# Eighteen instead of sixteen places in the attention layers' ring of gathered rows

## The edit

The ring has 18 places instead of 16. The two new ones are 1,024 columns of TA behind the part that the scores use, and the array that holds the vectors `a_src` and `a_dst`, which become halves of one array `a_both`. The loops over groups are unrolled 18 times instead of 16: 5 turns and 14 groups behind them, where there were 6 turns and 8 groups.

```diff
--- before.py
+++ after.py
@@ -29,7 +29,7 @@
 F_SRC, F_DST, F_TYPE, F_W, F_C = 0, 1, 2, 3, 6
 D_SRC, D_DST, D_C = 0, 1, 2
 GT = 8
-RR = 16
+RR = 18
 RS = 4
 LR = 4
 PACK = 4
@@ -177,8 +177,8 @@
         gamma = sb("gamma", [P, D])
         beta = sb("beta", [P, D])
         kern = sb("kern", [P, D])
-        a_src = sb("a_src", [P, NL, D])
-        a_dst = sb("a_dst", [P, NL, D])
+        a_both = sb("a_both", [P, 2, NL, D])
+        a_src, a_dst = a_both[:, 0], a_both[:, 1]
         b3 = sb("b3", [P, NL, D])
         firsts_i = sb("firsts_i", [P, 3, 3], I32)
         firsts = sb("firsts", [P, 3, 3])
@@ -331,8 +331,9 @@
         def three_places(t, at=0):
             return [t[:, at + i * GT * D:at + (i + 1) * GT * D].rearrange("p (j d) -> p j d", d=D) for i in range(3)]
         rows_in = ([row_ring[:, 0], row_ring[:, 1]] + three_places(flat(AGG)) + three_places(flat(X)) + three_places(flat(H))
-                   + three_places(recf, ring_at) + [t[:, at:at + GT * D].rearrange("p (j d) -> p j d", d=D) for t, at in ((words_t, 0), (col_f, P))])
-        assert len(rows_in) == RR and 3 * GT <= NB and P + GT * D <= NTB
+                   + three_places(recf, ring_at) + [t[:, at:at + GT * D].rearrange("p (j d) -> p j d", d=D) for t, at in (
+                       (words_t, 0), (col_f, P), (flat(TA), 2 * GT * P), (a_both[:].rearrange("p q l d -> p (q l d)"), 0))])
+        assert len(rows_in) == RR and 3 * GT <= NB and P + GT * D <= NTB and 2 * GT * P + GT * D <= NB * D and GT <= 2 * NL
 
         lo_ring = [t[:, o:o + GT * P].bitcast(BF16) for t, o in
                    ((flat(TB), 1024), (flat(TB), 1024 + GT * P), (flat(TA), 0), (flat(TA), GT * P))]
```

## What the kernel has to compute

```python
def _gat_layer(x, src, dst, ea, W, We, a_src, a_dst, a_edge, b, n):
    h = x @ W
    e = ea @ We
    s = (h @ a_src)[src] + (h @ a_dst)[dst] + e @ a_edge
    s = jax.nn.leaky_relu(s, 0.2)
    smax = jax.ops.segment_max(s, dst, num_segments=n)
    ex = jnp.exp(s - smax[dst])
    denom = jax.ops.segment_sum(ex, dst, num_segments=n)
    alpha = ex / denom[dst]
    return jax.ops.segment_sum(h[src] * alpha[:, None], dst, num_segments=n) + b
```

## Where the time went without the edit

| | before |
|---|---|
| median of 3 runs | 11874.83 us (11856.76 to 11875.83) |
| the profiled execution, its own time | 11874.76 us |
| its span | 11872.6 us |
| TensorE matmuls, busy | 9003.4 us (76%) |
| GpSimd, busy | 7562.1 us (64%) |
| VectorE, busy | 5066.0 us (43%) |
| chain that ended last | POOL 45%, PE 22%, issue 18%, DMA 7% |

### Its profile

The page is one execution under the profiler, slowest core; times in us unless marked ns, Lnnn a source line. Parts: engine busy times, 40 slices in busy tenths (PEclk is TensorE's granted clock), DMA queues, the critical chain, the costliest instruction groups (busy, mean ns, idle before and its releaser), DMA issues.

```text
span 11872.6 us, 231631 instructions
## 1 busy us (share of the span) xinstructions
PE 9003.4 (76%) x69500; PEld 8245.0 (69%) x69512; DVE 5066.0 (43%) x16205; ACT 1103.0 (9%) x4214; POOL 7562.1 (64%) x7201
## 2 busy tenths in 40 slices
PE   6666666664788889886879767977797779767976
PEld 5555555543788778886879667966696669666966
DVE  8655555555444435313172227222732273227322
ACT  0000000000133560000000000000000000000000
POOL 0588888887677667400067766775677667765776
PEclk6555555555899999998855555555555555555555
DMA  1233333332233441454661126111611161116111
GB/s 62 57 63 65 64 64 64 64 65 53 81 113 130 160 165 60 144 217 172 219 221 54 53 63 222 54 53 41 233 52 52 43 231 52 52 45 229 53 53 54
DMA packets 516694, 1184.93 MB, mean 100 GB/s; under 512 B 162552, under 2 KB 290723, under 8 KB 498578
## 3 DMA queue, kind: packets, MB, share of 16 engines
q1 hardware_dynamic: 281062, 797.91, 21.1%
q0 software_dynamic: 230240, 372.03, 12.2%
q10 hardware_dynamic: 5056, 10.16, 0.2%
HBM read 1026.39 MB, written 151.41 MB: 99 GB/s over the span
## 4 chain that ended last, share of the span: by engine, by line
POOL 45%; PE 22%; issue 18%; DMA 7%; DVE 6%; DVEq 2%; ACT 1%; POOLq 0%; ACTq 0%; SPq 0%
POOL AGG L773 7%; POOL rec_b L748 7%; POOL rec_dst L748 7%; POOL row_ring L773 6%; PE ps L983 6%; POOL X L773 5%; POOL REC L773 4%; POOL H L773 4%; PE ps L934 4%; PE ps L962 3%; DMA TB<-lo_d 2%; DMA TA<-lo_d 2%; PE ps L960 2%; POOL col_f L773 2%; DMA rec_dst<-rec_ring,pos_ring 2%
## 5 line engine op out<-in xcount | busy, mean ns | idle before, releaser
L932 PEld LDWEIGHTS ps<-ones_f,dw_ring 128*128 128x128 f32 x8320 | 2253.0, 331 | 944.5 <-issue 944.4
L1348 DVE TENSOR_SCALAR dw_ring<-col_f,t_lo,t_alpha 128x128 f32<-128x128 f32 x4160 | 1139.8, 366 | 3283.5 <-PE ps L934 3280.2
L932 PE MATMUL ps<-ones_f,dw_ring 128*128 128x1 f32 x8320 | 1813.5, 287 | 853.8 <-DMA X<-table,idx_ring 171.0
L773 POOL DMA_INDIRECT row_ring<-table,idx_ring x528 | 518.1, 981 | 1480.2 <-DMA table<-TA 1162.9
L748 POOL DMA_INDIRECT rec_b<-rec_ring,pos_ring x800 | 1008.7, 1261 | 566.5 <-DVE pos_ring L1276 323.0
L853 PE MATMUL ps<-row_ring,dw_ring 125*128 125x150 f32 x1600 | 682.7, 529 | 880.0 <-ACT bkt_seen L630 867.5
L748 POOL DMA_INDIRECT rec_dst<-rec_ring,pos_ring x800 | 1010.2, 1263 | 243.9 <-issue 236.6
L853 PEld LDWEIGHTS ps<-row_ring,dw_ring 125*128 125x128 f32 x1600 | 430.5, 330 | 904.1 <-ACT bkt_seen L630 891.5
L773 POOL DMA_INDIRECT H<-table,idx_ring x768 | 753.0, 981 | 467.9 <-issue 231.7
L773 POOL DMA_INDIRECT AGG<-table,idx_ring x792 | 783.7, 990 | 241.4 <-issue 241.4
L773 POOL DMA_INDIRECT X<-table,idx_ring x792 | 781.5, 987 | 241.4 <-issue 241.4
(11 more groups left out here) (432 smaller groups left out, 18860.4 us busy)
## 6 DMA issues: line engine op xcount, KB each, us to landing
REC<-adj SPq DMA_DIRECT2D x125, 1600.0 KB, 6.2
TB<-lo_d SPq DMA_DIRECT2D x265, 512.0 KB
TA<-lo_d SPq DMA_DIRECT2D x260, 512.0 KB
adj<-REC SPq DMA_DIRECT2D x125, 960.0 KB
TA<-rows_f SPq DMA_DIRECT2D x200, 500.0 KB, 5.0
TA<-rows_h SPq DMA_DIRECT2D x200, 250.0 KB, 5.4
rec_b<-rec_ring,pos_ring POOLq DMA_INDIRECT x800, 3.0
rec_dst<-rec_ring,pos_ring POOLq DMA_INDIRECT x800, 2.8
```

Source lines behind the costliest of these rows:

```text
L773: pool.indirect_dma_start(rows_in[place][:, j, :], None, tab, bass.IndirectOffsetOnAxis(ap=idx_ring[:, place, j:j + 1], axis=0)).then_inc( ...
L932: nc.tensor.matmul(psf[:, bass.ds(blocks[j] + W_SUM, 1)], dw_ring[:, u % 2, j, :], ones_f[:, 0:1], start=False, stop=False, skip_group_che ...
L1348: last = V.tensor_scalar(dw_ring[:, u % 2, j, :], col_f[:, 0:P], t_lo[:, tl], t_alpha[:, tl], ALU.is_equal, ALU.mult)
```

## Timing with the edit

Faster: a run takes 0.81% less time than it did.

The changed kernel took 11778.89 us (median; 11767.53 to 11779.94, 4 runs), the kernel before 11875.33 us beside it (11856.76 to 11888.95). The ratio is 0.9919, 95% interval 0.9906 to 0.9931: 96 us less. The profiled execution took 11778.23 us, with a span of 11776.1 us where it was 11872.6 us.

What follows compares the result with a forecast made beforehand. The prediction took GpSimd's gathers to bound the attention layers: five layers at 20.0 us saved give 11874.8 - 100 = 11775 us, with a few us a layer allowed for losses. It forecast 11776 us, 11755 to 11812 us 8 times in 10.

Steps and rivals of the forecast that it cites:

- GpSimd bounds an attention layer's weighted sum: In each attention layer's sum, GpSimd gathers 88 groups at 10.07 us each; TensorE needs only 6.7 us a group with stock.
- two groups a layer were gathered in GpSimd's idle time: Before each layer's refill: two groups move into idle time, leaving 86; each layer ends 20.0 us sooner, five give 100 us.
- The two groups fit into the idle time: Before the refill: two groups take 20 to 24 us of GpSimd's idle time, whose shortest reading is 49.70 us.
- The way to slower that the prediction named: Early gathers hold up scores or scans by over 20 us every layer; at 25 us, 11900 us; slower had chance 0.03.
- A few us a layer were allowed for contention and loop edges: Scores and scans: shared DMA engines, busy VectorE and ScalarE's extra index copies cost a few us; longer loop bodies add little.

## Afterwards

### Why the prediction was right

Forecast were 11776 us, between 11755 and 11812 us; 11778.89 us were measured.

**GpSimd bounds an attention layer's weighted sum, and a group of eight gathers costs it 10.0 us.** This step held. While gathered rows are at hand (the stock), TensorE takes 6.7 us for a group; once its stock is used up it goes at GpSimd's pace, 240 gathers in 300 us before the change and 241 after it. With 18 places and loops as in the changed kernel but only 16 groups gathered ahead of the sum, the kernel took 1.0005 times the time of before (0.9995 to 1.0014). So the deeper ring during the sum and the other unrolling together bring nothing that can be measured. The Trainium skill, "Perfetto Trace Analysis", section "What "DMA-bound" means", puts a kernel down as bound by the issuing engine where that engine's track is solid with DMA slices, and says that such a slice is the generation of descriptors and not the movement of data. The trace agrees: in those 300 us GpSimd issues without a gap above 0.31 us (its slices fill 227 us of them), while the DMA engines are busy for 0.18 of the time before the change and 0.21 after it. That the slices are the generation of descriptors, the trace doesn't show.

**The main cause: two groups a layer were gathered in GpSimd's idle time, while VectorE and TensorE ended the scores and the scans.** The refill is the part of the sum in which GpSimd gathers the groups that were not fetched ahead: 88 before the change, 86 after it. GpSimd had sat idle for 49.7 to 55.3 us before each refill; after the change it is 25.8 to 36.0 us. The stretch from the refill's start to the division by the weights' sums, right behind the layer's last product, shrank by 21.7 us a layer, 108.5 us in all; all other stretches together grew by 12.1 us, which leaves the 96 us. The forecast had 20.0 us and 100 us. The term was mis-sized by 8.5 us: in the third layer the mean cycle of a gather also fell from 1.260 to 1.258 us (885.6 us by 703, 864.0 us by 687), which is 1.5 us on 687 gathers beside the 20.2 us of the 16 taken out. With 18 places and 16 groups ahead the five stretches were already 3.0 us shorter than before the change; these are traces of one execution each, and what made the rest of the 8.5 us wasn't tried. The size differs with the step: with 14 groups instead of 16 in stock the same stretch was 92.3 us longer, with 20 instead of 18 it was 94.6 us shorter, so two groups were worth 92 to 109 us.

**The two groups fit into the idle time and slow the scores by about 1 us a layer.** That they fit was the forecast, and it held. From the first gather of a layer to its refill five layers took 1196.3 us against 1200.8 us. These windows of the kernel before lie in the scores of the third layer, the first with gathers beside them and the second when GpSimd had stopped (us, busy by engine with counts, clock, DMA share, GB/s):

```profile
8340.00:8500.00 160.00, 120.61 (x4032) 114.52 (x4032) 135.96 (x336) 17.67 (x84) 127.49 (x107) 0.50 0.94 317
8505.00:8520.00 15.00, 11.71 (x398) 11.13 (x396) 12.84 (x33) 1.47 (x7) 0.34 (x1) 0.50 0.75 257
```

The same distances from the first gather in the changed kernel, which still gathers in the second:

```profile
8301.00:8461.00 160.00, 120.25 (x4025) 114.19 (x4022) 138.09 (x337) 17.70 (x84) 125.68 (x113) 0.50 0.95 321
8466.00:8481.00 15.00, 11.11 (x376) 10.51 (x372) 12.76 (x31) 1.26 (x6) 11.65 (x12) 0.50 0.79 278
```

TensorE gets through 25.2 records a us beside gathers in either kernel (4032 and 4025 in 160 us). In the last 15 us it is 25.1 beside gathers and 26.5 without them, so the gathers do slow the end of the scores, by about 1 us of 15. The run with 18 places and 16 groups ahead points the same way: from first gather to refill it took 1191.9 us over the five layers, 4.4 us less than with 18 ahead. As the kernel before took 1200.8 us with 16 ahead, differences of this size are not clear of noise. The way to slower that the prediction named, early gathers that cost the scores over 20 us a layer, did not come about.

**A few us a layer were allowed for contention and loop edges.** About as much was lost, but elsewhere, and this step failed in its cause. Between the division and the next layer's first gather, four stretches took 12.6 us more, which the sum of the forecast had at nothing. There GpSimd is idle and TensorE multiplies the layer's rows with its weights. In the kernel before, the granted clock rose to full speed (2.4 GHz) in two of these stretches, for about 10 us in one and 14 us in the other (0.91 in the 5 us ahead of the second window below); these are its products by `w_mid` in the first of them:

```profile
9465.98 1.13 PE L908 MATMUL ps<-w_mid,xt_ring 128*128 128x128 f32 x8 [0.77 <-DVEq L1375]
...
9468.31 1.13 PE L908 MATMUL ps<-w_mid,xt_ring 128*128 128x128 f32 x8 [0.77 <-ACT xt_ring L655]
```

In the changed kernel the clock stayed at half (1.2 GHz) in the same place:

```profile
9404.59 2.05 PE L909 MATMUL ps<-w_mid,xt_ring 128*128 128x128 f32 x8 [0.77 <-DVEq L1376]
...
9408.26 2.05 PE L909 MATMUL ps<-w_mid,xt_ring 128*128 128x128 f32 x8 [0.77 <-DVEq L1376]
```

Windows of the kernel before in those two stretches, with the granted clock as the first number behind the last engine:

```profile
9466.00:9476.00 10.00, 6.38 (x47) 5.35 (x47) 5.81 (x9) 2.02 (x4) 0.00 (x0) 1.00 0.01 2
10668.00:10678.00 10.00, 5.49 (x39) 4.46 (x39) 5.62 (x10) 2.34 (x5) 0.00 (x0) 0.98 0.00 0
```

And of the changed kernel, where the same 47 records of the first stretch take 16 us instead of 10:

```profile
9404.00:9420.00 16.00, 11.72 (x47) 9.97 (x47) 6.58 (x11) 2.48 (x5) 0.00 (x0) 0.50 0.00 0
10588.00:10604.00 16.00, 11.72 (x47) 9.97 (x47) 6.61 (x11) 2.51 (x5) 0.00 (x0) 0.50 0.00 1
```

The four stretches took 46.6, 70.4, 66.4 and 65.4 us before and 46.3, 71.7, 71.7 and 71.7 us after: the last two account for 11.6 us of the 12.6. It is not a property of 18 places. With 18 places and 16 groups ahead the fourth stretch took 65.5 us, with the granted clock at 0.97 for 10 us of its products:

```profile
10658.00:10668.00 10.00, 5.80 (x43) 4.78 (x42) 6.11 (x10) 2.02 (x4) 0.00 (x0) 0.97 0.00 0
```

With 14 groups ahead one stretch took 65.3 us, and with 20 places, all filled ahead, one took 66.4 us. Why the clock rises in one stretch and not in another with the same instructions stays open. TensorE had waited 6.00 us for the last group of the third layer before the change and 5.71 us after it, so the wait ahead hardly differs.

Two errors of the forecast nearly cancel: 8.5 us more gained in the refills than forecast, and 12.6 us lost between the layers, which it hadn't foreseen. That the time is hit more closely than these steps is luck.

### What to carry to other kernels

Where one engine feeds a loop at a rate below the consumer's and sits idle before it, each item that it can prepare ahead is worth about one item of the feeder's time, up to the length of the idle time: here 9 to 11 us for a group of eight gathers, from 14 to 20 groups in stock. What counts is the number prepared before the loop starts, not the depth of the ring while it runs; a run that keeps the depth and takes away the early start tells the two apart. Buffers that are dead in one stage can give the places, as long as no data of that stage crosses them.

### What the runs showed of the hardware

A granted clock at half does not mean that TensorE is idle. In the third layer of the kernel before it is busy for the whole of this window, at 1.2 GHz:

```profile
8700.00:8720.00 20.00, 20.00 (x95) 20.00 (x95) 6.04 (x23) 0.59 (x3) 15.12 (x17) 0.50 0.19 52
```

The clock was no higher in the window from 8580 to 8600 us before it (0.50, also busy throughout), whereas it was full in the lighter stretch of dense products shown above (6.38 us busy in 10). The Trainium skill, "TensorE: Matmul & The Clock Gate", section "Part 1: The HAM clock gate (the "warmup" mystery)", has the throttled state as the default, which activity releases; in this window, by the profile's busy times, the trace doesn't agree.

A gather took four times as long beside one long operation of VectorE. The timeline of the kernel before shows it at the end of the third layer's refill:

```profile
9429.62 0.97 POOL L773 DMA_INDIRECT X<-table,idx_ring  x1 [0.30 <-issue]
9430.63 3.47 DVE L1776 SCALAR_TENSOR_TENSOR TB<-TB,b_mix 128x3200 f32<-128x3200 f32 x1
9430.90 4.02 POOL L773 DMA_INDIRECT X<-table,idx_ring  x1 [0.31 <-issue]
```

The gather beside the 3.47 us of VectorE lasted 4.02 us instead of 0.95 to 0.97 us. The Trainium skill, "SBUF — State Buffer", section "SBUF: two separate sides", says that VectorE and GpSimd share a pair of ports which one of them holds for a whole instruction while the other waits; for VectorE it names operations with two inputs in SBUF, like this one, against a GpSimd operation that reads SBUF. The trace agrees as to the wait: the gather ends 0.82 us after VectorE does. In both kernels just one gather of the refill is slowed so, 3.82 to 4.02 us long, in each of the three layers in which VectorE adds `b_mix`, and none in the other two; it costs about 3 us each time.
